# A memset of an unread tile behind every indirect DMA of a mixture-of-experts stage

## The chip, the cores and the metric

One core of one Trainium2 chip runs the whole network in one launch. The metric is the device time in microseconds (us) from the launch's start to its end. The comparison is between two kernels that compute the same; times are medians of several runs.

## The reference

A residual stream x of 32 x 128 tokens of width 128 goes through eight blocks, an attention-like one and a feed-forward one for each of four layers. The change touches only the last:

```python
def _L3_ffn_ref(x, router_w, router_bias, gate_w, up_w, down_w, sgate_w, sup_w, sdown_w):
    TOPK = 4                                      # of 32 experts, each 128 -> 128 -> 128
    flat = x.reshape(B * T, D)                    # 4096 x 128
    logits = flat.astype(jnp.float32) @ router_w.T + router_bias
    scores = jax.nn.softmax(logits, axis=-1)
    topk_scores, topk_idx = jax.lax.top_k(scores, TOPK)
    topk_scores = topk_scores / jnp.clip(topk_scores.sum(axis=-1, keepdims=True), 1e-12, None)
    h = jax.nn.silu(jnp.einsum('nd,ehd->neh', flat, gate_w)) * jnp.einsum('nd,ehd->neh', flat, up_w)
    expert_out = jnp.einsum('neh,edh->ned', h, down_w)
    sel = jnp.take_along_axis(expert_out, topk_idx[:, :, None], axis=1)
    out = (sel * topk_scores.astype(flat.dtype)[:, :, None]).sum(axis=1)
    out = out + jax.nn.silu(flat @ sgate_w.T) * (flat @ sup_w.T) @ sdown_w.T
...
x = x + _L3_ffn_ref(_layernorm(x, axis=-1), L3_ffn_router_w, ...)
```

## The kernel before

The kernel is written engine by engine: each phase is a block in which SyncE, GpSimd, TensorE, ScalarE and VectorE each have their own list of instructions, in the order in which the code writes them. Nothing reorders them. They meet through semaphores; `Counter.done(i)` is the value that a semaphore has when item i is finished. A `Chain` counts an instruction on a semaphore and lets the same engine wait for it before its next instruction.

The last phase is `gated_phase` ("m7"; the profile calls its tiles m_...). Only the chosen experts are computed for a token. The 4096 tokens are 32 tiles of 128, in two halves of 16 tiles, h = 0 and 1. For each half:

- VectorE's `route(h)` picks four experts for each token and works out the row of a table in HBM to which each of the token's four copies goes (`sent_to`). The rows of one expert stand together, padded to blocks of 128.
- GpSimd scatters the normed tokens: 64 indirect DMAs (16 tiles x 4 choices) of 128 rows each, L1311, one after the other into `in_rows`, all counted on one semaphore, `sent[h]`.
- The tiles: SyncE's `fetch(q)` loads pair q of blocks (48 pairs for each half, 96 in all) into one of six buffers (`XIN`). `fetch(0)` and `fetch(48)` wait for the last of the 64 scatters of their half. TensorE turns a block (L1388), multiplies by the expert's gate and up weights (L1393), turns the product (L1401) and multiplies by the down weights (L1406). ScalarE does the two copies and the SiLU, VectorE the product and the other copy. ScalarE writes the result into one of four pair buffers `yr` (`YOUT`, L1475) and SyncE stores it in `out_rows` (L1288).
- GpSimd gathers the four results of each token: 64 indirect DMAs, L1321, into sixteen buffers (`GOT`), after all stores of that half. VectorE's `add_row` (L1592) multiplies by the gate and adds to X; it does so for every pair of gathers that has landed.

SyncE's list for the pairs is one loop: load of pair q + 6, then store of pair q. So the load of pair 48 comes directly before the store of pair 42.

The shared expert (three matmuls in split precision, L128 to L130) is cut in two: one part stands before the tiles, the other behind them. VectorE adds the rows of half 0 among the tiles of half 1 and during the last shared steps; those of half 1 during the shared steps and at the end. The end of the kernel is the stores of X, a chunk as soon as its rows are added.

GpSimd's order in this phase: seven small instructions that make constants, 64 scatters of half 0, 64 of half 1, 64 gathers of half 0, 64 of half 1. It has nothing else to do here.

Of the kernel before, what the change touches and what calls it, by code (L numbers as in the profile page):

```python
# [17 lines left out]
F32 = mybir.dt.float32  # L18
# [10 lines left out]
D = 128  # L29
# [1104 lines left out]
def gated_phase(k, name, E, top, w_dram, shared, logits, out):  # L1134
# [20 lines left out]
    with ExitStack() as here:  # L1155
# [36 lines left out]
        first_row = k.sb(f"{name}_first", [128, E], F32, here)  # L1192
        past = k.sb(f"{name}_past", [128, E], F32, here)
        tab = k.sb(f"{name}_tab", [128, 1], F32, here)
        psa = [k.ps(f"{name}_psa{u}", here, (128, 2 * CH)) for u in range(2)]
        psb = [k.ps(f"{name}_psb{u}", here, (128, 2 * CH)) for u in range(2)]
        ps_in, ps_all, ps_tab = psa[0][:, :W], psa[1][:, :W], psb[0][:, :D]
# [2 lines left out]
        psg, psh = [a[:, :UP] for a in psa], [a[:, CH:CH + D] for a in psa]  # L1200
        const = k.chain("constants")
        link = k.chain("dve_steps")
        ready = k.counter("rev_ready", 1, slots=0)
        masks = k.counter("masks_ready", 2, slots=0)
        counted = k.counter("counted", 2, slots=0)
# [46 lines left out]
        def tile_steps(lo, hi, one):  # L1252

            for s in range(lo - 4, hi):
                for stage, ahead in (("turn", 4), ("first", 3), ("back", 1), ("second", 0)):
                    if lo <= s + ahead < hi:
                        one(s + ahead, stage)

        def place_of(g):

            c, m = divmod(g, TPC * top)
            j, t = divmod(m, TPC)
            return c * TPC + t, j

        @block.sync
        def _(sp):
            for n in range(shared):
                sp.dma_start(raw[:, n], w_dram[:, (E + n) * WC:(E + n + 1) * WC]).then_inc(w_in.sem, 16)
                sp.wait_ge(w_in.sem, w_in.done(n))
            sp.dma_start(wres[:, :FIRST * WC], w_dram[:, :FIRST * WC]).then_inc(res_in.sem, 16)  # L1270
            sp.wait_ge(known.sem, known.done(0))
            sp.dma_start(wres[:, FIRST * WC:], w_dram[:, FIRST * WC:E * WC]).then_inc(res_in.sem, 16)

            def fetch(q):
                if q % NP == 0:
                    sp.wait_ge(sent[q // NP].sem, sent[q // NP].done(HALF * top - 1))
                if q >= XIN:
                    sp.wait_ge(turned.sem, turned.done(2 * (q - XIN) + 1))
                sp.dma_start(xr[:, q % XIN], k.in_rows[q * UP:(q + 1) * UP, :D].rearrange("(t p) d -> p t d", p=D)) \
                    .then_inc(x_in[q % XIN].sem, 16)  # L1280

            for q in range(XIN):
                fetch(q)
            for q in range(2 * NP):
                if q + XIN < 2 * NP:
                    fetch(q + XIN)
                sp.wait_ge(ykept.sem, ykept.done(2 * q + 1))
                sp.dma_start(k.out_rows[q * UP:(q + 1) * UP].rearrange("(t p) d -> p t d", p=D), yr[:, q % YOUT]) \  # L1288
                    .then_inc(y_out[q % YOUT].sem, 16)
            for c in range(CHUNKS):  # L1290
                sp.wait_ge(finished.sem, finished.done(c))
                sp.dma_start(out[:, cols(c)], k.X[:, cols(c)]).then_inc(stored.sem, 16)
            sp.wait_ge(stored.sem, stored.done(CHUNKS - 1))

        @block.gpsimd
        def _(pool):
            const(pool, pool.iota(rev[:], [[1, E]], base=0, channel_multiplier=0, allow_small_or_imprecise_dtypes=True))
            const(pool, pool.memset(ones[:], 1.0))
            const(pool, pool.affine_select(out=before[:], in_=ones[:], compare_op=ALU.is_gt, fill=0.0,
                                           base=0, pattern=[[1, 128]], channel_multiplier=-1))  # L1300
            const(pool, pool.iota(steps_of[:], [[D, PARTS]], base=0, channel_multiplier=0,
                                  allow_small_or_imprecise_dtypes=True))
            const(pool, pool.memset(full[:], 1.0))
            const(pool, pool.memset(chain_mask[:], 1.0))
            const(pool, pool.memset(chain_mask[:].rearrange("p (e l) -> p e l", l=HALF)[:, :, 0:1], 0.0))
            pool.nop().then_inc(ready.sem, 1)
            for h in range(2):
                pool.wait_ge(routed.sem, routed.done(h))
                for i in range(h * HALF, h * HALF + HALF):
                    for j in range(top):  # L1310
                        pool.indirect_dma_start(k.in_rows[:],  # L1311
                                                bass.IndirectOffsetOnAxis(ap=k.sent_to[:, j, i:i + 1], axis=0),
                                                k.rows[:, i], None).then_inc(sent[h].sem, 16)
            for h in range(2):
                for v in range(YOUT):
                    pool.wait_ge(y_out[v].sem, y_out[v].done(((h + 1) * NP - 1 - v) // YOUT))
                for g in range(h * HALF * top, (h + 1) * HALF * top):
                    i, j = place_of(g)
                    if g >= GOT:
                        pool.wait_ge(weighed.sem, weighed.done(g - GOT))  # L1320
                    pool.indirect_dma_start(got[:, g % GOT], None, k.out_rows[:(h + 1) * NT * D],  # L1321
                                            bass.IndirectOffsetOnAxis(ap=k.sent_to[:, j, i:i + 1], axis=0)) \
                        .then_inc(gathered[g % GOT // 2].sem, 16)

        @block.tensor
        def _(pe):
# [49 lines left out]
            def expert_places(n):  # L1376
                _, found = nc.values_load_multi_w_load_instructions(
                    k.expert_of[0:1, n:n + LOAD], engines=[mybir.EngineType.PE], min_val=0, max_val=(E - 1) * WC,
                    skip_runtime_bounds_check_because="VectorE counts experts from zero and takes the minimum with E - 1")
                expert.update(zip(range(n, n + LOAD), found))  # L1380
# [103 lines left out]
        def _(dve):  # L1484
# [100 lines left out]
            def add_row(g):  # L1585
                i, j = place_of(g)
                dve.wait_ge(gathered[g % GOT // 2].sem, gathered[g % GOT // 2].done(g // GOT))
                if j > 0:
                    dve.wait_ge(weighed.sem, weighed.done(g - TPC))
                elif g % TPC == 0:  # L1590
                    dve.wait_ge(zout.sem, zout.done(i // TPC))
                add = dve.scalar_tensor_tensor(k.X[:, cols(i, D)], got[:, g % GOT], k.gates[:, j, i:i + 1],  # L1592
                                               k.X[:, cols(i, D)], ALU.mult, ALU.add)
                add.then_inc(weighed.sem, 1)
                if g % (TPC * top) == TPC * top - 1:
                    dve.wait_ge(weighed.sem, weighed.done(g))
                    dve.nop().then_inc(finished.sem, 1)
# [1409 lines left out]
def network(nc, a, out):  # L3007
    with ExitStack() as ctx, ExitStack() as early:
# [60 lines left out]
        k.rest("b2_turned", "blank_rows")  # L3069
        early.close()  # L3070
        gated_phase(k, "m7", 32, 4, a["L3f_w"], 4, logits(32), out)


# [72 lines left out]
```

## Time and profile before

| what | value |
|---|---|
| median of 3 runs | 2197.84 us (2189.0 to 2570.93) |
| profiled execution, its own time | 2196.27 us |
| its span, first to last instruction | 2194.5 us |
| mean granted clock of TensorE | 0.856 of full |
| busy: TensorE, VectorE, ScalarE, GpSimd | 70%, 50%, 43%, 44% |
| the last stage | 1780 to 2194.5 us |
| its indirect DMAs | 128 scatters, 128 gathers |

The span is 1.8 us less than the execution's own time, so a shift of the last instruction in the span is a shift of the time. The highest of the three runs is a disturbed one. A busy share is an average over all eight blocks; for the change only the last stage counts.

### The profile page before, as it was taken

How to read it: one execution, taken by the hardware profiler on the slowest of the kernel's cores; microseconds unless marked ns; L12 is line 12 of the kernel's file. 1: busy time of each engine (PE TensorE's matmuls, PEld its weight loads, DVE VectorE, ACT ScalarE, POOL GpSimd, SP SyncE). 2: the span in 40 equal slices, each digit the busy share in tenths (PEclk: the TensorE clock that was granted, in tenths of full speed). 3: DMA queues.
4: the chain of work that ended last, by engine and by line, in shares of the span. 5: the costliest groups of instructions: out<-in, count | busy, mean ns of one | idle time of the engine just before them, and what ended most of it. 6: DMA issues, size and time to landing. Idle time of an engine off the chain costs nothing. (4 is left out here: it accounts for less than half of the span.)

```text
span 2194.5 us, 36814 instructions
## 1 busy us (share of the span) xinstructions
PE 1525.5 (70%) x10590; PEld 1257.5 (57%) x10590; DVE 1100.2 (50%) x3313; ACT 945.1 (43%) x2167; POOL 959.3 (44%) x1277
## 2 busy tenths in 40 slices
PE   2008982499991488885009929999999747499982
PEld 2007982388991377774009917777777535377761
DVE  3402227554225577775202235776766676444663
ACT  0003431364330387882004425656766523266640
POOL 1274551484551411210464555763432007773656
PEclk9999995699996599996559957888999858699996
DMA  5716862213762233320223243433434022365632
GB/s 146 325 55 168 231 172 77 85 44 112 213 205 89 64 87 97 89 56 1 88 65 103 63 141 106 133 97 87 103 107 115 23 96 89 106 183 144 176 94 63
DMA packets 210389, 246.56 MB, mean 112 GB/s; under 512 B 35936, under 2 KB 168416, under 8 KB 208800
## 3 DMA queue, kind: packets, MB, share of 16 engines
q1 hardware_dynamic: 188832, 199.22, 31.8%
q0 software_dynamic: 21376, 45.13, 6.3%
q8 instruction: 88, 1.44, 0.3%
q14 instruction: 93, 0.76, 0.1%
HBM read 150.15 MB, written 94.10 MB: 111 GB/s over the span
## 5 line engine op out<-in xcount | busy, mean ns | idle before, releaser
L926 POOL DMA_INDIRECT out_rows<-m_yr,ids x220 | 211.3, 960 | 235.4 <-DVE ids L1110 190.2
L1053 ACT ACTIVATE m_hf<-m_psu,m_b 128x256 f32<-128x256 f32 x284 | 116.7, 470 | 359.9 <-PE m_psu L995 359.8
L538 POOL DMA_INDIRECT in_rows<-Y,sent_to x192 | 201.9, 1052 | 148.0 <-issue 57.6
L1008 PEld LDWEIGHTS m_psy<-m_raw,m_hf 128*128 128x128 f32 x1760 | 213.3, 192 | 5.5
L995 PE MATMUL m_psu<-m_xt,m_raw 128*128 128x256 f32 x880 | 213.4, 386 | 2.2 <-DVE m_xt L1099 1.2
L1008 PE MATMUL m_psy<-m_raw,m_hf 128*128 128x128 f32 x1760 | 213.7, 275 | 0.0
L2884 DVE TENSOR_REDUCE a_mx<-a_pss 128x4 f32<-128x512 f32 x256 | 171.8, 682 | 75.4 <-PE a_pss L2655 75.0
L982 PE MATMUL m_pst<-ident,select 128*128 128x128 f32 x220 | 43.6, 281 | 199.3 <-DMA select<-in_rows 197.5
L2814 ACT ACTIVATE Y<-a_psx 128x512 f32<-128x512 f32 x256 | 151.8, 597 | 62.1 <-PE a_psx L2672 54.5
L995 PEld LDWEIGHTS m_psu<-m_xt,m_raw 128*128 128x128 f32 x880 | 161.7, 194 | 21.2 <-issue 3.1
L2672 PEld LDWEIGHTS a_psx<-a_stat,a_ring 128*128 128x128 f32 x1024 | 162.9, 211 | 16.5 <-issue 5.3
L2672 PE MATMUL a_psx<-a_stat,a_ring 128*128 128x128 f32 x1024 | 165.3, 287 | 0.2
L1321 POOL DMA_INDIRECT m_got<-out_rows,sent_to x128 | 123.2, 963 | 92.9 <-DMA out_rows<-m_yr 47.9
L1311 POOL DMA_INDIRECT in_rows<-Y,sent_to x128 | 127.8, 999 | 63.7 <-issue 38.7
L982 PEld LDWEIGHTS m_pst<-ident,select 128*128 128x128 f32 x220 | 28.4, 146 | 202.7 <-DMA select<-in_rows 198.9
L1099 DVE COPY m_xt<-m_pst 128x256 f32<-128x256 f32 x110 | 45.7, 416 | 189.7 <-PE m_pst L982 189.7
L1943 PE MATMUL a_pso<-Y,select 128*128 128x128 f32 x1024 | 136.4, 279 | 0.0
L1943 PEld LDWEIGHTS a_pso<-Y,select 128*128 128x128 f32 x1024 | 132.5, 196 | 2.6
L1119 DVE TENSOR_TENSOR m_yr<-m_psy,m_b 128x256 f32<-128x256 f32 x71 | 30.2, 425 | 186.6 <-PE m_psy L1008 186.6
L2655 PE MATMUL a_pss<-a_ring,a_stat 96*128 96x512 f32 x256 | 115.1, 492 | 11.4 <-DVE a_mx L2884 8.6
L1393 PE MATMUL m_psa<-m_experts,m_xt 128*128 x384 | 118.3, 390 | 0.8 <-ACT m_xt L1465 0.6
L2566 POOL COPY select<-a_vx 128x64 f32<-128x64 f32 x128 | 29.5, 236 | 190.0 <-PE a_pso L2688 189.5
(373 smaller groups left out, 3562.9 us busy)
## 6 DMA issues: line engine op xcount, KB each, us to landing
m_raw<-in_L0f_w SPq DMA_DIRECT2D x41, 512.0 KB, 3.7
m_raw<-in_L0x_w SPq DMA_DIRECT2D x39, 512.0 KB
in_rows<-xn SPq DMA_DIRECT2D x7, 2448.0 KB, 31.9
select<-in_rows SPq DMA_DIRECT2D x110, 136.0 KB
a_ring<-mov_long SPq DMA_DIRECT2D x384, 32.0 KB
a_stat<-stat_long SPq DMA_DIRECT2D x48, 256.0 KB, 4.2
m_xr<-in_rows SPq DMA_DIRECT2D x96, 128.0 KB
out_rows<-m_yr SPq DMA_DIRECT2D x96, 128.0 KB
```

The source lines that it names most:

```text
L538: pool.indirect_dma_start(k.in_rows[:], bass.IndirectOffsetOnAxis(ap=k.sent_to[:, j, i:i + 1], axis=0), rows[:, i], None).then_inc(sem, 16)
L926: pool.indirect_dma_start(k.out_rows[:], bass.IndirectOffsetOnAxis(ap=k.ids[:, n:n + 1], axis=0), yr[:, b % OUT, i], None).then_inc(y_out[ ...
L995: last = pe.matmul(psu[b % 2][:, f * B:f * B + B], raw[:, n % RAW, f * D:f * D + D], xt[:, b % 2], start=True, stop=True)
L1008: last = pe.matmul(psy[b % 2][:, D * i:D * i + D], hf[:, b % 2, f * B + D * i:f * B + D * i + D], raw[:, v, UP + f * D:UP + f * D + D], st ...
L1053: last = act.activation(hf[:, b % 2, part], psu[b % 2][:, part], func, bias=b1[:, v, f:f + 1])
L1311: pool.indirect_dma_start(k.in_rows[:], bass.IndirectOffsetOnAxis(ap=k.sent_to[:, j, i:i + 1], axis=0), k.rows[:, i], None).then_inc(sent[ ...
L1321: pool.indirect_dma_start(got[:, g % GOT], None, k.out_rows[:(h + 1) * NT * D], bass.IndirectOffsetOnAxis(ap=k.sent_to[:, j, i:i + 1], axi ...
L1393: pe.matmul(psg[n % 2], xt[:, n % 2], wres[:, bass.ds(expert[n], UP)], start=True, stop=True) \
L1943: last = pe.matmul(pso[j % 2][:, D * o:D * o + D], window, prob[:, j % 2, g, D * (h % 4):D * (h % 4) + D], start=r == 0, stop=r == OCT - 1)
L2672: last = pe.matmul(psx[g % 2][:, D * h:D * h + D], ring[:, s, g, h, D * (n % 2):D * (n % 2) + D], stat[:, C % 2, g, b * D:b * D + D], star ...
L2814: act.activation(prob[:, n % 2, g], psx[g % 2][:], ACT.Exp, scale=scale).then_inc(probs.sem, 1)
L2884: dve.tensor_reduce(mx[:, n % 2, 4 * g:4 * g + 4], pss[g % 2][:].rearrange("p (h q) -> p h q", h=4), AX.X, ALU.max).then_inc(maxed.sem, 1)
```

## The change

GpSimd clears a tile of 128 x 256 float32, `unread`, behind each of the 256 indirect DMAs of the last stage. The tile is new, nobody reads it, and it is allocated behind all others, so no other tile moves. The clearing goes through a `Chain` of its own, so that GpSimd's next instruction waits until the memset is done. It doesn't wait for the DMA, neither for its data nor otherwise than by standing behind it.

```diff
         tab = k.sb(f"{name}_tab", [128, 1], F32, here)
+        unread = k.sb(f"{name}_unread", [128, 2 * D], F32, here)
...
         link = k.chain("dve_steps")
+        quiet = k.chain("pauses")
...
+        def pause(pool):
+            quiet(pool, pool.memset(unread[:], 0.0))
+
...
                         pool.indirect_dma_start(k.in_rows[:],
                                                 bass.IndirectOffsetOnAxis(ap=k.sent_to[:, j, i:i + 1], axis=0),
                                                 k.rows[:, i], None).then_inc(sent[h].sem, 16)
+                        pause(pool)
...
                     pool.indirect_dma_start(got[:, g % GOT], None, k.out_rows[:(h + 1) * NT * D],
                                             bass.IndirectOffsetOnAxis(ap=k.sent_to[:, j, i:i + 1], axis=0)) \
                         .then_inc(gathered[g % GOT // 2].sem, 16)
+                    pause(pool)
```

In the changed kernel the scatter is L1316, the gather L1327 and the memset L1262. GpSimd's instructions from the last constants through both halves' scatters to the gathers, before (semaphores are used again from earlier phases and keep their first name: s_second_product is the count of routed halves, s_w_in0 and its like the four counts of stored pairs):

```order
L1304 MEMSET m_chain 128x512 [waits s_constants]
L1305 MEMSET m_chain 128x32 [waits s_constants]
L1311 DMA in_rows<-Y,sent_to 32256x136 [waits s_constants,s_second_product]
L1311 DMA in_rows<-Y,sent_to 32256x136 x63
L1311 DMA in_rows<-Y,sent_to 32256x136 [waits s_second_product]
L1311 DMA in_rows<-Y,sent_to 32256x136 x63
L1321 DMA m_got<-out_rows,sent_to 128x128 [waits s_w_in0,s_w_in1,s_bo_added,s_tposed]
```

The same engine after, from the last constants to the second scatter:

```order
L1309 MEMSET m_chain 128x512 [waits s_constants]
L1310 MEMSET m_chain 128x32 [waits s_constants]
L1316 DMA in_rows<-Y,sent_to 32256x136 [waits s_constants,s_second_product]
L1262 MEMSET m_unread 128x256
L1316 DMA in_rows<-Y,sent_to 32256x136 [waits s_pauses]
```

What was a row of 63 scatters without a wait is now a scatter and a memset by turns, and each scatter waits for the memset before it. The gathers read the same way; no other engine's list is changed.

## Rows read from the trace of the kernel before

**Rows 1.** Table of stretches; columns: stretch, length, busy us of each engine, clock, DMA.

```profile
core 0: us, PE busy (x) PEld busy (x) DVE busy (x) ACT busy (x) POOL busy (x), PEclk, DMA share, GB/s
...
1850.00:1880.00 30.00, 4.47 (x13) 1.54 (x11) 24.99 (x86) 0.95 (x2) 23.59 (x22) 0.59 0.15 49
1880.00:1897.00 17.00, 0.49 (x2) 0.29 (x2) 0.00 (x0) 0.00 (x0) 12.73 (x15) 0.50 0.24 74
...
1950.00:1980.00 30.00, 29.66 (x174) 22.56 (x174) 14.18 (x58) 20.74 (x87) 18.19 (x19) 1.00 0.62 173
...
2160.00:2180.00 20.00, 2.75 (x7) 1.53 (x7) 6.95 (x19) 0.00 (x0) 15.17 (x16) 0.57 0.24 66
2180.00:2195.00 15.00, 0.00 (x0) 0.00 (x0) 3.07 (x10) 0.00 (x0) 7.55 (x8) 0.50 0.20 57
```

**Rows 2.** GpSimd's groups from 1800 on; busy us, mean ns, idle before, releasers.

```profile
L1311 POOL DMA_INDIRECT in_rows<-Y,sent_to x128 | 127.8, 999 | 63.7 <-issue 38.7 <-DVE sent_to L1531 25.0
L1321 POOL DMA_INDIRECT m_got<-out_rows,sent_to x128 | 123.2, 963 | 92.9 <-DMA out_rows<-m_yr 47.9 <-issue 32.4 <-DVE X L1592 12.6
```

**Rows 3.** GpSimd's timeline, scatters; start, length, instruction, idle before.

```profile
1807.12 1.11 POOL L1311 DMA_INDIRECT in_rows<-Y,sent_to  x1 [25.01 <-DVE sent_to L1531]
...
1872.72 1.47 POOL L1311 DMA_INDIRECT in_rows<-Y,sent_to  x1 [0.30 <-issue]
...
1890.66 0.96 POOL L1311 DMA_INDIRECT in_rows<-Y,sent_to  x1 [0.30 <-issue]
1891.92 0.96 POOL L1311 DMA_INDIRECT in_rows<-Y,sent_to  x1 [0.30 <-issue]
...
1972.73 0.96 POOL L1311 DMA_INDIRECT in_rows<-Y,sent_to  x1 [0.30 <-issue]
```

**Rows 4.** Chain of work that ended last; start, length, link.

```profile
1891.92 2.29 DMA in_rows<-Y,sent_to
1894.22 2.25 DMA m_xr<-in_rows
1896.51 0.49 PE m_psb L1388
...
2127.47 2.53 DMA m_got<-out_rows,sent_to
```

**Rows 5.** SyncE's timeline: store 41, load of pair 48, store 42, store 47.

```profile
1989.37 0.36 SPq L1288 DMA_DIRECT2D out_rows<-m_yr  x1
1989.84 0.40 SPq L1279 DMA_DIRECT2D m_xr<-in_rows  x1
1991.59 0.36 SPq L1288 DMA_DIRECT2D out_rows<-m_yr  x1
...
2000.62 0.36 SPq L1288 DMA_DIRECT2D out_rows<-m_yr  x1
```

**Rows 6.** Timelines of ScalarE (copy for pair 46) and TensorE (half 1's first block).

```profile
1998.49 0.28 ACT L1475 ACTIVATE m_yr<-m_psb 128x128 f32<-128x128 f32 x1 [0.42 <-PE m_psb L1406]
...
2000.61 0.41 PE L1388 MATMUL m_psb<-ident,m_xr 128*128 128x128 f32 x2 [0.33 <-issue]
```

**Rows 7.** GpSimd's timeline, gathers: first of half 0, one that waits, half 1's ends.

```profile
2003.45 0.98 POOL L1321 DMA_INDIRECT m_got<-out_rows,sent_to  x1 [29.76 <-DMA out_rows<-m_yr]
...
2075.16 0.94 POOL L1321 DMA_INDIRECT m_got<-out_rows,sent_to  x1 [1.09 <-DVE X L1592]
...
2107.91 1.29 POOL L1321 DMA_INDIRECT m_got<-out_rows,sent_to  x1 [18.16 <-DMA out_rows<-m_yr]
...
2188.90 0.95 POOL L1321 DMA_INDIRECT m_got<-out_rows,sent_to  x1 [0.31 <-issue]
```

**Rows 8.** VectorE's timeline: first row added, and the last seven of half 0.

```profile
2014.70 0.37 DVE L1592 SCALAR_TENSOR_TENSOR X<-m_got,gates,X 128x128 f32<-128x128 f32 x1
...
2102.46 1.92 DVE L1592 SCALAR_TENSOR_TENSOR X<-m_got,gates,X 128x128 f32<-128x128 f32 x7
```

**Rows 9.** GpSimd's timeline at the kernel's start: memsets; L632 waits for L631.

```profile
0.88 4.18 POOL L188 MEMSET xn<- 128x4896 f32 x1 [0.37 <-ACTq L142]
5.00 0.31 POOL L190 MEMSET Y<- 128x256 f32 x1
...
45.06 0.31 POOL L631 MEMSET r_chain<- 128x256 f32 x1
45.43 0.11 POOL L632 MEMSET r_chain<- 128x8 f32 x1
```

**Rows 10.** VectorE's timeline: the copy that releases the scatters; a two-input product.

```profile
1806.63 0.20 DVE L1531 CAST sent_to<-m_at 128x64 uint32<-128x64 f32 x1
...
1872.33 1.02 DVE L1529 TENSOR_TENSOR m_eq<-m_got,m_row 128x512 f32<-128x512 f32 x1
```

## The prediction

> **What bounds the kernel now.** I read the table of stretches first, then GpSimd's groups, then the chain of work that ended last, then the timelines of GpSimd, SyncE, ScalarE and VectorE where one hands over to another. All times below are microseconds from the start of the span of the profiled execution.
>
> The table of stretches [rows 1] tells three things about the last stage. From 1850 to 1897 TensorE is nearly idle while GpSimd issues scatters: GpSimd is the bound. From 1897 to 2104 TensorE is busy all the time (29.66 of 30 us in the stretch shown): the tiles are the bound. After 2130 TensorE thins out again and from 2160 on only GpSimd is busy: the gathers are the bound. So of GpSimd's four runs (64 scatters and 64 gathers for each half) the first and the last lie open, and the middle two lie beside the tiles.
>
> GpSimd's groups [rows 2] give 999 and 963 ns for a scatter and a gather, and an idle time before each, mostly "issue". The start-to-start distance is the number to use: the 64 scatters of half 0 start at 1807.12 and the last at 1890.66, those of half 1 end with the start at 1972.73 [rows 3], and undisturbed ones stand 1.26 apart (0.96 busy, 0.30 gap). Gathers stand 1.25 apart; the last 64 start at 2107.91 and end with the start at 2188.90, so 63 distances take 80.99 [rows 7].
>
> The hand-over at the first scatter run is in the chain [rows 4]: scatter 64 starts at 1890.66, its rows are there at 1894.22, the first tile load takes 2.25, and TensorE starts at 1896.51. From the start of the last scatter to the moment at which SyncE may load is 3.56.
>
> **What the change adds.** A memset of 128x256 behind each of 256 DMAs, and, since the helper counts it on a semaphore and waits for that count, a wait in the next instruction. Queued behind the wait is the next scatter or gather, and nothing else of GpSimd's. Call d what this adds to the distance between two of them.
>
> The trace has this memset elsewhere, with a wait behind it: it starts at 45.06, takes 0.31, and the next, waiting instruction starts at 45.43 [rows 9]. That is 0.37 from start to start. It has no memset behind an indirect DMA, so the gap of 0.30 is what is open. A DMA that waits for VectorE starts 0.29 after VectorE's copy ends (1806.63 + 0.20 to 1807.12 [rows 3, 10]), so a wait released by the memset costs up to 0.3, as much as the gap that is there now. The ends: if the memset starts right at the DMA's end, even a little before it (an instruction that waits for nothing starts 0.06 before its forerunner's end: 0.88 + 4.18 against 5.00 [rows 9]), d is -0.06 + 0.31 + 0.29 - 0.30 = 0.24. If the gap stands both before the memset and before the DMA, d is 0.31 + 0.30 = 0.61. If the gap belongs partly to the DMA's end and partly to the next one's start (say 0.09 before the memset, 0.28 behind it), d is 0.38. I take 0.37, the memset's own distance in [rows 9], which lies in the middle of these. Below 0.24 I see no way while the wait stands.
>
> The Trainium skill (GPSIMD Engine Reference, section 2.1) says that each of GpSimd's cores goes on to the next instruction when its own share is done, and section 4 that only a pair of cores makes the descriptors. By that six cores would clear their part of the tile during the DMA, but the pair would clear theirs behind it, so the memset's 0.31 would not shrink and the sum would stay. No row shows the cores apart.
>
> **Run 1, scatters of half 0, open.** 63 memsets stand between first and last: 63 x 0.37 = 23.3. The first tile moves by that, since TensorE has nothing else to do there (it idles from 1880 [rows 1]).
>
> **Run 2, scatters of half 1, beside the tiles of half 0.** The last one moves by 127 x 0.37 = 47.0, to 2019.7, and its rows are there 3.56 later, at 2023.3. Today that is 1976.3, and SyncE asks for it only at 1989.84, when it loads pair 48 [rows 5]; 13.5 us of slack. After the change SyncE comes there at 1989.84 + 23.3 = 2013.1 and waits 10.2. Queued behind that wait are the stores of y: pair 42 is stored directly after the load of pair 48 [rows 5], and y has four buffers, so ScalarE cannot write pair 46 before the store of pair 42 has landed. SyncE issues that store 0.4 after its load, at 2023.7, and a store has landed and released its waiter some 2.5 after its issue (from 2000.62 to the gather at 2003.45, less the 0.3 of a start [rows 5, 7]): 2026.2. ScalarE's copy for pair 46 is today at 1998.49 [rows 6], so unhindered at 2021.8. The stall is 4.4. Written with d, half 1's tiles start later by the larger of 63d and 127d - 19.3 (1976.3 + 0.4 + 2.5 - 1998.5); they cross at d = 0.30. With 0.37 it is 27.7: TensorE's first product of half 1 goes from 2000.61 [rows 6] to 2028.3.
>
> **Run 3, gathers of half 0, beside the tiles of half 1.** They start 2.84 after the tiles of that half do (2003.45 - 2000.61) and then take 1.62 each instead of 1.25. VectorE adds their rows from 2014.70 on; the seven that end with row 63 start at 2102.46 [rows 8], so row 57 is wanted 101.85 after the half's start and each row 1.54 after the other. Today GpSimd is faster than VectorE and waits for free buffers (1.09 idle at 2075.16 [rows 7]); that slack of GpSimd takes the memsets in. Row 57's pair would be there at 2.84 + 57 x 1.62 + 0.94 + 2.53 (landing [rows 4]) = 98.7 after the half's start, 2.4 before row 56 is wanted (101.1). Nothing is lost as long as d is under 0.41; beyond it VectorE, and with it the tiles, wait 57 x (d - 0.41). The 64 gathers are done at 2.84 + 64 x 1.62 = 106.5, and the first gather of half 1 waits for the last tiles' stores until 107.3 (2107.91 - 2000.61): cover enough by under 1 us. Cost 0, and that of a thin cover.
>
> **Run 4, gathers of half 1, open.** 63 x 0.37 = 23.3. Behind the last one stand its landing and two adds of VectorE, as before. TensorE has nothing left to do after 2180 [rows 1], and VectorE follows the gathers.
>
> **The sum.** 27.7 + 23.3 = 51.0 on the profiled execution's 2196.27: 2247.3. That execution lies 1.6 below the median of the runs, so I say 2248, slower by 2.3%. As a formula for d from 0.30 to 0.41: 190d - 19.3; below 0.30 it is 126d. The bound of 2% (about what a measurement of this kernel can tell from no change) is 43.9 us here, and it is reached at d = 0.33. The forecast is thus close to it.
>
> **VectorE beside the memsets.** Scatters that run beside VectorE's long two-input products take 1.47 instead of 0.96 (1872.72, beside the product of 1.02 at 1872.33 [rows 3, 10]). They sum to 127.8 - 128 x 0.96 = 4.9 us in [rows 2]. They come at VectorE's times, so they stay, and I add nothing. The Trainium skill (SBUF — State Buffer, "Who interferes with whom") says that a VectorE instruction with two SBUF inputs contends with a GpSimd instruction that reads SBUF and not with one that only writes. The row at 1872.72 agrees for the scatter if it reads its indices and rows there, and the memset only writes, so by this rule it is not lengthened; if it were, by the 0.5 of that row, four memsets of route 1 would add 2 us.
>
> **Rivals.**
> 1. The gap swallows part of the memset (not slower). Place: between a DMA's end and the next one's start, all four runs. If what stands there now is mostly the start of the next DMA, and the memset starts at the DMA's very end, d is 0.24: 126 x 0.24 = 30.2, 2226, or 1.4%, within the bound. It decides for every d below 0.33. For it: the 0.29 behind VectorE's copy is a start cost as large as the whole gap. Against it: the memset's own distance of 0.37, and that a start is paid again behind the wait. Chance 0.24.
> 2. The gap is paid twice, d near 0.6. The tiles of half 1 start 127 x 0.6 - 19.3 = 56.9 later; gathers then outlast the tiles: 2.84 + 64 x 1.85 = 121.2 against 107.3, another 13.9; then 37.8. Sum 108.6, 2305. For it: a DMA behind a DMA waits for nothing and still has 0.30, which may be its own end. Chance 0.13.
> 3. The memset costs 0.37 but SyncE's queue does no harm (the rows of half 1 land in time, or the buffers cover it): 126 x 0.37 = 46.6, 2243, slower by 2.1%. Against it: 13.5 us of slack against 64 x 0.37 = 23.7. Chance 0.12.
> 4. The change doesn't do what it says, or pauses help: the memsets could be left out as unread (the order of instructions has all 256), or space between the scatters could shorten the long ones, which is 4.9 us at most. 2191 to 2198. Chance 0.03.
>
> **How the numbers follow.** The forecast (d from 0.33 to 0.45) has 0.48. Within 2% are rival 1, part of rival 3 and of the forecast's edge, and rival 4: 0.28. Faster 0.02, slower 0.70. The range leaves out most of rival 2 above and rival 4 below: 2216 (d = 0.16, a little under rival 1) to 2296 (d = 0.56).
>
> **What the profile after would show.** 256 memsets of about 0.31 in the last stage; scatters starting 1.63 apart; the last scatter of half 1 near 2020; SyncE idle for 10 us before the load of pair 48; half 1's tiles from 2028; no wait of gathers on VectorE in run 3; gathers of half 1 from 2136 to 2240. Wrong if: the distance is under 1.55 or over 1.75, the wait of SyncE is missing, or VectorE waits for gathers among the tiles.

## The result and the profile after

| | before | after |
|---|---|---|
| median of 10 runs each | 2192.65 us | 2228.68 us (2221.95 to 2238.8) |
| ratio after / before, 95% interval | | 1.0172 [1.0142, 1.0202] |
| profiled execution: time, span | 2196.27, 2194.5 us | 2225.64, 2223.9 us |

The change costs 36.0 us of medians, 1.7%. The forecast was 2.3% and its range 2216 to 2296, so the time lies in the range, but on the other side of the 2% bound, which the interval just reaches. The ratio leaves out one disturbed run of before (2570.93).

The stage begins at other times in the two profiles: the first scatter starts at 1807.12 before and at 1798.79 after, though nothing ahead of it was changed. Over all profiles of this study it lies between 1798.79 and 1813.52. So I count everything from the first scatter of the same profile. The last column is the difference, and it is the cost of the change.

| from the first scatter, us | before | after | difference | forecast |
|---|---|---|---|---|
| last scatter of half 0 | 84.80 | 102.10 | +17.3 | +23.3 |
| first tile on TensorE | 89.39 | 106.62 | +17.2 | +23.3 |
| last scatter of half 1 | 165.61 | 203.39 | +37.8 | +47.0 |
| half 1's first block on TensorE | 193.49 | 211.26 | +17.8 | +27.7 |
| first gather of half 0 | 196.33 | 215.97 | +19.6 | +27.7 |
| first gather of half 1 | 300.79 | 318.89 | +18.1 | +27.7 |
| last gather of half 1 | 381.78 | 419.50 | +37.7 | +51.0 |
| end of the span | 387.38 | 425.11 | +37.7 | +51.0 |

The 37.7 of the stage less the 8.3 by which it began earlier is the 29.4 by which the spans differ. The medians' 36.0 agrees with the stage, not with the two spans. The lesson for reading: the unchanged part ahead of the stage differs between two profiles by more than one term of this sum is worth.

The table of stretches after the change answers to [rows 1]. Columns as there.

```profile
core 0: us, PE busy (x) PEld busy (x) DVE busy (x) ACT busy (x) POOL busy (x), PEclk, DMA share, GB/s
1850.00:1880.00 30.00, 2.67 (x4) 0.64 (x4) 18.47 (x33) 0.26 (x1) 24.98 (x38) 0.50 0.12 42
1880.00:1912.00 32.00, 6.27 (x24) 4.37 (x24) 1.55 (x6) 4.13 (x13) 26.15 (x42) 0.53 0.24 74
1950.00:1980.00 30.00, 29.44 (x174) 22.36 (x173) 14.18 (x58) 20.87 (x87) 23.97 (x38) 1.00 0.62 170
2190.00:2224.00 34.00, 1.11 (x4) 0.71 (x4) 7.53 (x22) 0.00 (x0) 23.28 (x37) 0.50 0.18 52
```

The picture is that of before. GpSimd has twice as many instructions in a stretch (38 where 22 and 19 stood) and TensorE is as full among the tiles (29.44 of 30 us). So run 2 and run 3 lie beside the tiles as they did.

GpSimd's groups of the last stage after, as in [rows 2]:

```profile
L1316 POOL DMA_INDIRECT in_rows<-Y,sent_to x128 | 126.6, 989 | 61.2 <-POOL m_unread L1262 35.0 <-DVE sent_to L1538 25.0 <-issue 1.3
L1327 POOL DMA_INDIRECT m_got<-out_rows,sent_to x128 | 124.1, 969 | 50.3 <-POOL m_unread L1262 24.6 <-DMA out_rows<-m_yr 14.0 <-DVE X L1599 9.9
L1262 POOL MEMSET m_unread<- 128x256 f32 x256 | 83.3, 326 | 0.2
```

All 256 memsets are there, 326 ns each, and they have almost no idle time before them. What was "issue" before a scatter is now a wait for the memset: 35.0 us for 126 of them, 0.28 each.

GpSimd's timeline at the end of run 1 and of run 2 answers to [rows 3]:

```profile
1899.33 0.96 POOL L1316 DMA_INDIRECT in_rows<-Y,sent_to  x1 [0.28 <-POOL m_unread L1262]
1900.29 0.33 POOL L1262 MEMSET m_unread<- 128x256 f32 x1
1900.89 0.96 POOL L1316 DMA_INDIRECT in_rows<-Y,sent_to  x1 [0.28 <-POOL m_unread L1262]
...
2002.18 0.96 POOL L1316 DMA_INDIRECT in_rows<-Y,sent_to  x1 [0.28 <-POOL m_unread L1262]
```

This is the price of a step. The memset starts where the DMA ends (1899.33 + 0.96 = 1900.29), takes 0.33, and the next DMA starts 0.28 behind it. The distance is 1.57 instead of 1.26: 0.33 + 0.28 have come in and the old gap of 0.30 has gone. So d = 0.31 from the rows, 0.305 from 63 distances of run 2 without one that is longer (an extra 0.98 before the scatter at 1980.24, the "issue 1.3" of the group). The gathers stand 1.55 apart instead of 1.25, d = 0.298.

That longer distance is no chance event. In the change and in the experiments covered_runs, wide512, thin and copy (below) the same scatter, the 50th of half 1, has 1.26 of idle time before it. In the change, open_runs, wide512 and copy the 50th gather of half 1 has 1.67 (thin: 1.87), and it lies in the open run 4. GpSimd's timeline after:

```profile
2194.64 0.33 POOL L1262 MEMSET m_unread<- 128x256 f32 x1
2196.64 0.95 POOL L1327 DMA_INDIRECT m_got<-out_rows,sent_to  x1 [1.67 <-issue]
```

Before has neither, and late_wait, with as many memsets but no DMA that waits for one, has neither too. The profile names nothing that GpSimd waited for, so the cause stays open. It is a cost of the change of its own, 1.4 us in run 4, and the prediction has no term for it.

The chain of work that ended last, after, at the hand-over of run 1, answers to [rows 4]:

```profile
1899.33 0.96 POOL in_rows L1316
1900.89 2.28 DMA in_rows<-Y,sent_to
1903.19 2.17 DMA m_xr<-in_rows
```

The DMA's link begins with the start of the 64th scatter, 1900.89, and SyncE loads 2.30 later. The same is in [rows 4]: the link begins at 1891.92 and the load at 1894.22. The prediction took the scatter at 1890.66 for the last of half 0. It is the 63rd, and its "3.56" is one scatter distance too long.

SyncE's timeline after, around the load of pair 48, answers to [rows 5]:

```profile
1998.79 0.36 SPq L1293 DMA_DIRECT2D out_rows<-m_yr  x1
2004.47 0.36 SPq L1284 DMA_DIRECT2D m_xr<-in_rows  x1
2004.88 0.86 SPq L1293 DMA_DIRECT2D out_rows<-m_yr  x1
```

ScalarE's and TensorE's rows of the same moment answer to [rows 6]; the first is ScalarE's timeline, the second TensorE's:

```profile
2008.10 0.28 ACT L1482 ACTIVATE m_yr<-m_psb 128x128 f32<-128x128 f32 x1 [0.60 <-DMA out_rows<-m_yr]
```

```profile
2010.05 0.41 PE L1395 MATMUL m_psb<-ident,m_xr 128*128 128x128 f32 x2 [0.34 <-issue]
```

The new wait is there. SyncE issues store 41 at 1998.79 and would load 0.47 later, as in [rows 5]; it loads at 2004.47, exactly 2.29 behind the last scatter's start at 2002.18. It waits 5.2 us. The store queued behind it is late, and ScalarE waits for it, but only 0.60. That is all that remains of the forecast stall of 4.4. (In the kernel before, ScalarE never waits for a store in this stage.)

The gathers after, GpSimd's timeline, answer to [rows 7]:

```profile
2014.76 0.99 POOL L1327 DMA_INDIRECT m_got<-out_rows,sent_to  x1 [11.28 <-DMA out_rows<-m_yr]
...
2113.92 0.95 POOL L1327 DMA_INDIRECT m_got<-out_rows,sent_to  x1 [0.27 <-DMA out_rows<-m_yr]
2117.68 1.03 POOL L1327 DMA_INDIRECT m_got<-out_rows,sent_to  x1 [2.48 <-DMA out_rows<-m_yr]
...
2218.29 0.95 POOL L1327 DMA_INDIRECT m_got<-out_rows,sent_to  x1 [0.27 <-POOL m_unread L1262]
```

The 64 gathers of half 0 end and GpSimd still idles 2.48 before half 1's first one, which waits for the last tiles' stores. Before, it idled 18.16 there. The cover was used up almost wholly, and nothing was lost. VectorE does wait for the last gathers of half 0, 0.51 at 2113.28 and 3.64 at 2117.53, but behind its last work for the tiles (a copy at 2111.69), where the gathers are the bound anyway. From 2117.68 to 2218.29 run 4 takes 100.61 instead of 80.99.

### The profile page after: what moved, and what is told of

It reads as the page before. It is cut to its first block and busy times, and to the rows that moved or that the text cites. A ratio compares the mean times of both kernels' runs of the same rounds, so it can differ in the third digit from the quotient of the medians.

```text
span 2223.9 us, 37184 instructions
## 1 busy us (share of the span) xinstructions
PE 1519.7 (68%) x10590; PEld 1251.2 (56%) x10590; DVE 1102.9 (50%) x3313; ACT 944.6 (42%) x2167; POOL 1038.6 (47%) x1533
## 5 line engine op out<-in xcount | busy, mean ns | idle before, releaser
L538 POOL DMA_INDIRECT in_rows<-Y,sent_to x192 | 198.1, 1032 | 150.3 <-issue 57.6
L2679 PEld LDWEIGHTS a_psx<-a_stat,a_ring 128*128 128x128 f32 x1024 | 158.2, 205 | 16.1 <-issue 5.1
L1316 POOL DMA_INDIRECT in_rows<-Y,sent_to x128 | 126.6, 989 | 61.2 <-POOL m_unread L1262 35.0
L1327 POOL DMA_INDIRECT m_got<-out_rows,sent_to x128 | 124.1, 969 | 50.3 <-POOL m_unread L1262 24.6
L1099 DVE COPY m_xt<-m_pst 128x256 f32<-128x256 f32 x110 | 45.7, 416 | 191.8 <-PE m_pst L982 191.8
L1616 DVE TENSOR_TENSOR m_hrow<-m_curved,m_psa 128x128 f32<-128x128 f32 x192 | 55.4, 288 | 130.9 <-ACT m_curved L1477 129.4
```

Of the source, the lines that this page charges most:

```text
L538: pool.indirect_dma_start(k.in_rows[:], bass.IndirectOffsetOnAxis(ap=k.sent_to[:, j, i:i + 1], axis=0), rows[:, i], None).then_inc(sem, 16)
L1316: pool.indirect_dma_start(k.in_rows[:], bass.IndirectOffsetOnAxis(ap=k.sent_to[:, j, i:i + 1], axis=0), k.rows[:, i], None).then_inc(sent[ ...
L2679: last = pe.matmul(psx[g % 2][:, D * h:D * h + D], ring[:, s, g, h, D * (n % 2):D * (n % 2) + D], stat[:, C % 2, g, b * D:b * D + D], star ...
```

## The experiments

Two questions stood open after the result. One was where the time is paid (which of the four runs); the other was what makes up d. The first two runs answer the first. "Stage" is the end of the span counted from the first scatter, against 387.38 before.

### Only the open runs, only the covered runs

```diff
-                        pause(pool)            # scatters
+                        if h == 0:
+                            pause(pool)
...
-                    pause(pool)                # gathers
+                    if h == 1:
+                        pause(pool)
```

> Memsets only behind the 64 scatters of half 0 and the 64 gathers of half 1, the runs beside which no other engine has work. Theory (only open runs count, at 0.305 us a memset with its wait): first tile 17 us later after the first scatter, last run of gathers 19.6 us longer, 36 us in all, ratio 1.016 to 1.018, the same as the whole change. Rival (all 256 memsets carry the loss, through the stores of y behind SyncE's load and through VectorE): half of it, about 18 us, ratio 1.008.

The opposite edit, `h == 1` at the scatters and `h == 0` at the gathers:

> Memsets only behind the 64 scatters of half 1 and the 64 gathers of half 0, beside the tiles. Theory: 64 x 0.305 = 19.5 us against 19.3 us of cover for the scatters, and the gathers within VectorE's pace: 0 to 1 us, ratio 0.998 to 1.002. Rival (all 256 carry the loss): about 18 us, ratio 1.008.

| | time | ratio to before | half 1's first block | first gather of half 1 | stage |
|---|---|---|---|---|---|
| open_runs | 2229.97 | 1.0161 [1.0102, 1.022] | +18.1 | +17.7 | +37.6 |
| covered_runs | 2195.47 | 0.9998 [0.9973, 1.0023] | +0.4 | +1.0 | +1.4 |

Half of the memsets carry the whole price and the other half next to none: +37.6 against the change's +37.7, and covered_runs equals before within its interval. In covered_runs the last scatter of half 1 is late by 19.6, which is more than SyncE's slack, and SyncE waits for it. GpSimd's groups of covered_runs show that the memsets did their 0.28 of waiting there too, and SyncE's timeline behind it shows the wait.

```profile
L1316 POOL DMA_INDIRECT in_rows<-Y,sent_to x128 | 127.6, 997 | 63.0 <-DVE sent_to L1540 25.0 <-issue 20.8 <-POOL m_unread L1262 17.2
```

```profile
1983.93 0.36 SPq L1293 DMA_DIRECT2D out_rows<-m_yr  x1
1988.99 0.36 SPq L1284 DMA_DIRECT2D m_xr<-in_rows  x1
```

From 1984.40, where SyncE would have loaded, to 1988.99 it waits 4.6, and half 1's first block is later by only 0.4. A wait of SyncE of that length is covered by the four buffers of y. So at d = 0.31 runs 2 and 3 cost nothing that the timed runs can tell from zero, to some 5 us either way; the one profile has +1.4.

### A wider memset: does the formula hold beyond its corners?

```diff
-            quiet(pool, pool.memset(unread[:], 0.0))
+            quiet(pool, pool.memset(unread[:].bitcast(BF16), 0.0))
```

The same bytes as 512 elements of two bytes; the wait stays.

> The memset clears twice the elements (512 of two bytes in the same tile), wait as in the change. Memset 0.54 us, so 0.52 us a distance. Theory (larger of 63d and 127d - 19.3 for the tiles of half 1, gathers of half 0 outlast the tiles by 9 to 11 us, 63d at the end): 88 us, ratio 1.038 to 1.042, with SyncE waiting over 25 us before the load of pair 48. Rival (only 126d, covered runs stay free): 65 us, ratio 1.030.

2287.89 us, 1.042 [1.0359, 1.0482]; stage +89.0. GpSimd's timeline of wide512 at the end of run 2, then SyncE's and ScalarE's at the load of pair 48:

```profile
2036.69 0.54 POOL L1262 MEMSET m_unread<- 128x512 bf16 x1
2037.51 0.96 POOL L1316 DMA_INDIRECT in_rows<-Y,sent_to  x1 [0.28 <-POOL m_unread L1262]
```

```profile
2020.87 0.36 SPq L1293 DMA_DIRECT2D out_rows<-m_yr  x1
2039.80 0.36 SPq L1284 DMA_DIRECT2D m_xr<-in_rows  x1
```

```profile
2042.48 0.45 ACT L1482 ACTIVATE m_yr<-m_psb 128x128 f32<-128x128 f32 x2 [12.90 <-DMA out_rows<-m_yr]
```

The memset takes 0.54 and the DMA again starts 0.28 behind it, so d = 0.517 (median distance 1.78). Now each mechanism that the prediction named bites. SyncE waits 18.5 (2020.87 + 0.47 to 2039.80), ScalarE waits 12.90 for the store behind it, and half 1's first block is late by 45.1. The gathers of half 0 outlast the tiles: the first of half 1 starts 119.1 behind that block instead of 107.3, another 11.8. Run 4 takes 112.97 instead of 80.99, another 32.0. 45.1 + 11.8 + 32.0 = 88.9. VectorE's wait for gathers, which the prediction put at nothing up to d = 0.41, is there too, among the tiles of half 1:

```profile
2103.82 0.35 DVE L1599 SCALAR_TENSOR_TENSOR X<-m_got,gates,X 128x128 f32<-128x128 f32 x1 [0.51 <-DMA m_got<-out_rows,sent_to]
```

From that half's first block on TensorE to its last it is 104.3 here and 98.5 in before and after: 5.7 more, where the prediction's 57 x (d - 0.41) gives 6.1. It costs nothing on top, since GpSimd's gathers end later still. So the prediction's structure for a large d is right. Only SyncE's wait is shorter than the expectation has it, by over 6 us. The theory's own terms give 19.7 (last rows at 127 x 0.52 + 3.56, SyncE at 63 x 0.52), so the expectation's "over 25" didn't follow from them; the other 1.2 is mostly the 3.56 that should have been 2.30.

### What d is made of: thin, late_wait, signal, thin_late

Four kernels change the instruction between the DMAs or the wait for it. The first keeps the wait and shortens the memset:

```diff
-        unread = k.sb(f"{name}_unread", [128, 2 * D], F32, here)
+        unread = k.sb(f"{name}_unread", [128, 1], F32, here)
```

> The memset clears one element a partition instead of 256, wait as in the change. From the rows: memset of one element about 0.10 to 0.12 us, started at the DMA's end, then 0.28 us to the next DMA. Theory (distance is DMA + memset + 0.28): 1.35 us, d = 0.09, 11 us in all, ratio 1.005. Rival (a memset has a floor or a switch cost of 0.3 us whatever its size): distance near 1.55 us, 36 us, ratio 1.016.

The second keeps the memset and moves its wait behind the next DMA, so that it is met long before it is asked for:

```diff
-            quiet(pool, pool.memset(unread[:], 0.0))
+            if quiet.count:
+                pool.wait_ge(quiet.sem, quiet.count)
+            quiet.count += 1
+            pool.memset(unread[:], 0.0).then_inc(quiet.sem, 1)
```

> All 256 memsets, but each waits for the one before it in place of the DMA waiting: no scatter or gather waits for a memset any more. Theory A (every indirect DMA pays its start of 0.28 us behind whatever stands before it, and the memset starts at the DMA's end): distance of two scatters stays 1.57 us, ratio 1.016. Theory B (the 0.28 us is the price of the wait, and a DMA in the queue starts at once behind the memset): distance 1.3 us, ratio 1.00 to 1.003.

The third keeps the signal and the wait and leaves out the memset:

```diff
-            quiet(pool, pool.memset(unread[:], 0.0))
+            quiet(pool, pool.nop())
```

> No memset: behind each scatter and gather GpSimd only counts its own semaphore with an empty instruction and the next DMA waits for that count. Theory A (the wait costs the 0.11 us by which the gap after a waited memset, 0.28, exceeds the one after an unwaited memset, 0.17): gap 0.41 us between DMAs, distance 1.37, 14 us, ratio 1.006. Theory B (the 0.30 us gap between two DMAs covers the wait, since the count is there when the DMA is decoded): distance stays 1.26 us, ratio 1.000.

The fourth is the one-column memset with the late wait, the first and second edits together.

> One element a partition, and the wait moved from the DMA to the next memset. Theory (an unwaited DMA starts 0.17 us behind a memset, whatever its length, where it starts 0.30 us behind a DMA): memset 0.11 + 0.17 = 0.28 us against the gap of 0.30, distance 1.24 us, 0 to 3 us faster than before, ratio 0.998 to 1.000. Rival (a fixed cost of about 0.13 us stays with each DMA and only its place is different): distance 1.37 us, 14 us slower, ratio 1.006.

GpSimd's timelines of thin, late_wait, signal and thin_late, one after the other:

```profile
1900.47 0.11 POOL L1262 MEMSET m_unread<- 128x1 f32 x1
1900.86 0.96 POOL L1316 DMA_INDIRECT in_rows<-Y,sent_to  x1 [0.28 <-POOL m_unread L1262]
```

```profile
1901.22 0.33 POOL L1265 MEMSET m_unread<- 128x256 f32 x1
1901.71 0.96 POOL L1319 DMA_INDIRECT in_rows<-Y,sent_to  x1 [0.17 <-issue]
```

```profile
1901.28 0.95 POOL L1316 DMA_INDIRECT in_rows<-Y,sent_to  x1 [0.30 <-POOLq L1262]
```

```profile
1902.02 0.11 POOL L1265 MEMSET m_unread<- 128x1 f32 x1
1902.32 0.96 POOL L1319 DMA_INDIRECT in_rows<-Y,sent_to  x1 [0.19 <-issue]
```

| kernel | memset | gap behind it | distance | d | time | ratio to before | stage |
|---|---|---|---|---|---|---|---|
| before | none | 0.30 | 1.263 | | 2192.65 | | |
| the change | 0.33 | 0.28 | 1.567 | 0.30 | 2228.68 | 1.0172 [1.0142, 1.0202] | +37.7 |
| wide512 | 0.54 | 0.28 | 1.780 | 0.52 | 2287.89 | 1.042 [1.0359, 1.0482] | +89.0 |
| thin | 0.11 | 0.28 | 1.348 | 0.09 | 2211.91 | 1.007 [1.0039, 1.0101] | +12.9 |
| late_wait | 0.33 | 0.17 | 1.455 | 0.19 | 2220.96 | 1.011 [1.0037, 1.0183] | +22.1 |
| signal | none | 0.30 | 1.263 | 0 | 2198.93 | 0.9995 [0.9959, 1.0031] | +0.5 |
| thin_late | 0.11 | 0.19 | 1.263 | 0 | 2195.77 | 0.9996 [0.9967, 1.0024] | +0.2 |

The distance is the median of run 2, and d its difference from before. Distances are start to start and firm; starts and ends of single instructions on GpSimd are rough in the profile, so how a distance divides into memset and gap is less so. Each ratio is against the runs of before made with it. With the wait kept (thin, the change, wide512) d is the memset + 0.28 - 0.30 in all three. The 0.28 doesn't depend on the memset's length. Of the 0.30 that stands between two DMAs without a memset nothing is left in front of the memset. thin's stage is +12.9 where 11 was expected; 1.6 of it is the idle time before the 50th gather of half 1, told of above.

late_wait missed what either theory gave: the gap behind the memset falls to 0.17, neither to nearly nothing nor staying at 0.28. So waiting for the memset costs 0.11 of the 0.28, and the other 0.17 is paid by a DMA behind a memset even when it waits for nothing. thin_late, whose theory expected a distance of 1.24, shows what becomes of the rest: 0.11 + 0.19 = 0.30, the old gap to the hundredth. A short memset lies wholly inside the gap between two DMAs, as long as the second does not wait for it. In signal the count is given 0.04 behind the DMA's end and the next DMA starts 0.26 behind that, again inside the 0.30, so its theory B holds and the count and the wait cost nothing there.

Together: without a wait the next DMA starts at the later of DMA end + 0.30 and memset end + 0.17 (late_wait: 0.33 + 0.17 = 0.50 behind the DMA; thin_late: 0.30). With the wait it starts at memset end + 0.28. The rule with the wait holds in three kernels. The one without is read off late_wait and thin_late, one for each of its two terms, and no third kernel tried it. Why 0.17 is the least, and which of the two DMAs the other 0.13 of the gap belongs to, the runs don't tell.

No kernel of the study is faster than before: signal and thin_late equal it within their intervals.

### Work that reads: a copy in the memset's place

```diff
-            quiet(pool, pool.memset(unread[:], 0.0))
+            quiet(pool, pool.tensor_copy(unread[:, :D], k.ident[:]))
```

This copies 128 x 128 float32 of the identity instead of clearing.

> In place of the memset GpSimd copies a tile of 128 x 128 (the identity) into the unread one, so it reads SBUF as well, and the next DMA waits for it as in the change. Undisturbed it should take 0.20 to 0.25 us, distance 1.46, 0.20 us a step. Theory (what VectorE's two-input products lengthen is GpSimd work that reads SBUF, and the memset escaped because it only writes): some of the copies beside route(1)'s products take 0.5 us or more longer, where no memset of the change took over 0.4 us. Rival (only the making of descriptors is lengthened): all copies stay under 0.3 us.

One execution of each: 2233.08 us against 2180.14 before, a single time that lies below all others of before (2183.08 and up), so no ratio is drawn from them; the stage, counted in its own profile, is +42.6. Undisturbed copies take 0.30, not the 0.20 to 0.25 expected. GpSimd's timeline of copy, two of the long ones, and VectorE's at one of them:

```profile
1855.48 0.74 POOL L1262 COPY m_unread<-ident 128x128 f32<-128x128 f32 x1
...
1869.14 0.67 POOL L1262 COPY m_unread<-ident 128x128 f32<-128x128 f32 x1
```

```profile
1868.48 1.17 DVE L1536 TENSOR_TENSOR m_eq<-m_got,m_row 128x512 f32<-128x512 f32 x1
```

A copy that starts within a VectorE product of two SBUF inputs doesn't end before the product does: it ends 0.14 to 0.16 behind it (1855.48 + 0.74 is 1856.22, the product that began at 1855.39 ends at 1856.08). Eleven of the 256 copies take over 0.5 in this way, up to 0.78, and three of the eight products of L1536 take 1.17 where they take 1.02 in [rows 10]. So theory and not rival came true. In the change all 256 memsets take between 324 and 347 ns, though 23 of them start within such a product. This fits a contention for reads that a memset, which only writes, has no part in; that it is the reading and not something else about a copy is argued, from the rule below. Had the memsets read, the same pause would have cost more: in the open runs the copies are lengthened by some 5 us in all (63 take 21.8 in run 1 and 21.3 in run 4, where 63 x 0.302 is 19.0), and the stage is +42.6 where the change has +37.7, in one profile each. The rule that the prediction cited from the Trainium skill (SBUF — State Buffer, "Who interferes with whom") is borne out by both rows.

## Why the prediction was right and where it was wrong

**What bounds the kernel: right.** Runs 1 and 4 open, runs 2 and 3 beside the tiles. open_runs and covered_runs show it by +37.6 and +1.4.

**The size of d: the term that was mis-sized.** The prediction took 0.37 and measured is 0.305. The structure of the sum held, and this term was too large by a fifth. The prediction gave three readings of the 0.30 gap, and took the middle by the distance from a memset to a waiting memset in [rows 9], with "say 0.09 before the memset, 0.28 behind it". The 0.28 behind it was right. There is nothing before it. The row that should have decided was the 0.29 between VectorE's copy and the scatter that waits for it: it says that a start behind a wait costs as much as the whole gap, which leaves nothing for the DMA's end. That was written into rival 1 as its argument, with a chance of 0.24. With the memset's measured 0.33 in place of 0.31 and no overlap of 0.06, rival 1's mechanism gives 0.33 + 0.28 - 0.30 = 0.31. So rival 1 had the right place and the right verdict (within 2%, though the interval reaches 1.0202), with a d too low by as much as the forecast's was too high. The distance of 0.37 in [rows 9] belongs to other instructions: between two memsets there stands 0.06, not the 0.28 of a DMA.

**Run 1: mechanism right, size off.** 63 x 0.305 = 19.2; measured 17.3. The other 2 us are scatters that met VectorE's products less often: over run 1 the scatters' lengthening sums to 5.2 before and 3.3 after. In the first run the old distances hold several that took 1.47, and "they stay" failed in part, as some of VectorE's moments now fall on a memset, which they don't lengthen. GpSimd's and VectorE's timelines after:

```profile
1853.25 1.46 POOL L1316 DMA_INDIRECT in_rows<-Y,sent_to  x1 [0.28 <-POOL m_unread L1262]
1854.71 0.33 POOL L1262 MEMSET m_unread<- 128x256 f32 x1
...
1861.58 0.96 POOL L1316 DMA_INDIRECT in_rows<-Y,sent_to  x1 [0.28 <-POOL m_unread L1262]
```

```profile
1853.18 0.69 DVE L1511 TENSOR_TENSOR m_bits<-m_eq,m_got 128x512 bf16<-128x512 f32 x1
...
1861.72 1.02 DVE L1536 TENSOR_TENSOR m_eq<-m_got,m_row 128x512 f32<-128x512 f32 x1
```

The scatter that starts just behind the product's start (1853.25 behind 1853.18) takes 0.50 more; the one that starts just ahead of it (1861.58, product at 1861.72) takes none. The length follows from the product's end: the first scatter ends at 1854.71, 0.84 behind the product (1853.87), and so does the one at 1872.72 in [rows 3, 10] (1874.19 behind 1873.35). In the profiles of before and after, all 24 scatters that start within a product of two SBUF inputs with over 0.12 of it to go end 0.83 to 0.85 behind it, so the later a scatter starts in the product, the less it loses.

**Run 2: the rule right, its constant wrong by one scatter.** With 2.30 instead of 3.56 the last rows of half 1 are there at 1975.03 before, SyncE's slack is 14.8, and the tiles of half 1 are later by the larger of 63d and 127d - 20.6. These meet at d = 0.32, so at the real d the stall is at its edge: last scatter +37.8, less 20.6, is 17.2, the same as the first tile's +17.2. Measured is +17.8. The 0.6 over is ScalarE's wait: store 42 was issued at 2004.88 and released ScalarE at 2008.10, 3.2 later where 2.5 was assumed. Its issue alone took 0.86 instead of 0.36. In wide512 the same store, issued at 2040.21 among the same loads, released ScalarE after 2.3, so why it was slow after the change is not shown. With wide512's last scatter (+66.25) the corrected rule gives 45.7, and 45.1 was measured. So of the 27.7 of this step, 4.1 was d in 63d (0.065 x 63), 2.0 the lengthened scatters and 3.8 the stall (4.4 forecast, 0.6 measured), which all but vanishes at the smaller d.

**Run 3: right.** Cost 0, and the cover was thin: 2.48 of idle time left. The first gather comes 1.9 later behind the tiles than before: the store of pair 47 is issued 0.9 behind half 1's first block (2010.98) where before it was issued together with it, and releases the gather 1.0 slower. It cost nothing. VectorE waits for gathers only behind the tiles, and wide512 shows what lies past the edge.

**Run 4: mechanism right, size off.** Measured 19.6, forecast 23.3. With the gathers' own d 63 x 0.298 = 18.8; the extra idle time before the gather at 2196.64 adds 1.4, and gathers that VectorE's products lengthen less give back 0.5. So the sum is near 63 x 0.305 = 19.2 in part by luck.

**The rivals.** Rival 2 (gap paid twice) is excluded by the rows. Rival 3 (SyncE's queue harmless) came nearly true by the second of the two reasons that it gave: the rows of half 1 do not land in time, but the y buffers cover a wait of 5. Its d of 0.37 was wrong, so its sum was too. Rival 4 is excluded: all memsets run.

**Its own signs.** It called itself wrong if the distance was under 1.55 or over 1.75; it is 1.57. The wait of SyncE is there, half as long as forecast. VectorE waits for no gather among the tiles. The last gather ends the kernel as said.

## What to carry to other kernels

A small instruction between two DMAs of GpSimd costs its own time plus 0.28 less the 0.30 gap that it replaces if the DMA waits for it, and nothing if it is short and the DMA doesn't; so look at the wait before the work. Multiply the per-instruction price only over the stretches in which that engine is the bound, and for the covered ones find the slack in start times of the exact last item: here one scatter too early shifted the corner at which a stall begins by 1.26 us. When two profiles are compared, count from the first event of the changed stage, because what runs ahead of it varies by more than many changes are worth (here by 14.7 us over ten profiles).

## What the runs showed of the hardware

- Between two indirect DMAs of GpSimd stand 0.30. They can cover an instruction of 0.11 wholly (thin_late), and a count given 0.04 behind the first DMA, with a wait for it, adds nothing (signal, 1.26 and 1.26). A DMA starts 0.28 behind a memset that it waits for (thin, the change, wide512) and 0.17 behind one that it doesn't (late_wait). A memset starts right at the DMA's end.
- A memset on GpSimd goes by its elements in a partition and not by its bytes: 0.11 for 1, 0.33 for 256 of four bytes, 0.54 for 512 of two bytes, which are the same bytes. In the kernel before, 512 elements of four bytes take 0.52 too (L1304).
- A GpSimd instruction that starts within a VectorE product of two SBUF inputs ends a nearly fixed time behind the product, 0.83 to 0.86 for a scatter and 0.14 to 0.16 for a copy of 128 x 128 (up to 1.65 and 0.78 in all, for 0.96 and 0.30 undisturbed). Two scatters of wide512 and three of copy that start in the product's first 0.04 keep their time. A memset keeps its time (324 to 347 ns). Beside a copy three of eight products took 1.17 instead of 1.02.
